# Attention pipeline of a gated cross-attention layer: four of its pieces change places

### What does this kernel compute?

```python
x = x + tanh(g_xattn[0]) * xattn(layernorm(x), ctx, ctx, mask, W_out, scale, log_C)
x = x + tanh(g_ffn[0]) * ffn(layernorm(x), W_gate, W_in, b_in, W_out, b_out)
# xattn, 16 heads of 16: u = q @ k.T * scale / sqrt(16); logits = tanh(u) * exp(log_C)
#   masked; attn = softmax(logits); out = concat(attn @ v) @ W_out.T
# ffn, 8 experts: the best 2 by x @ W_gate, weights by softmax over the two;
#   y = gelu(x @ W_in[e] + b_in[e]) @ W_out[e] + b_out[e]; the weighted sum of both
# x: (8, 256, 256); ctx: (8, 120, 256); W_in: (8, 256, 1024); W_out: (8, 1024, 256)
```

### Which lines change?

- TensorE turns the normalised rows of sequence b-2 in step b, after its scores, where it turned those of b-1 at the end of step b. The values of the first half (`values(b, 0)`) come ahead of gate and projection. Within them the weighted sums come ahead of the sums of the heads, with the same semaphore raised at the end.
- ScalarE keeps the values before it copies the turned rows, and copies these after the first exp.
- VectorE normalises the query rows of b+1 in step b (before: of b+2), right after `attend`, and takes the statistics of b+2 there too (before: of b+3, at the end).
- POOL takes the four low parts of the first expert's weights, one in each of steps 4 to 7, where VectorE took them in steps 5, 6 and 7. The reciprocal roots for the query rows are those of b+2.

```diff
--- before.py
+++ after.py
@@ -381,15 +381,32 @@
                         if choose_next and k == 0 and s == ST - 1:
                             choice(b + 1)
 
+            def first_low(piece):
+
+                c = piece % 2
+                if piece < 2:
+                    pool.wait_ge(w_in_high, 1)
+                    raw, high, low = w_in_raw[0][:, c, :], w_in_sb[0][:, 0, c, :], w_in_sb[0][:, 1, c, :]
+                else:
+                    pool.wait_ge(w_out_high, 1)
+                    half = slice(c * HP, (c + 1) * HP)
+                    raw, high, low = (w_out_raw[0][:, half, :], w_out_sb[0][:, 0, half, :],
+                                      w_out_sb[0][:, 1, half, :])
+                ins = pool.tensor_tensor(low, raw, high, ALU.subtract)
+                if piece == 3:
+                    ins.then_inc(w_split, 1)
+
             def step(b):
                 if 0 <= b - 2:
                     choice(b - 2)
+                if 4 <= b < B:
+                    first_low(b - 4)
                 if 0 <= b - 1 < B:
                     rstd(b - 1, mv2, ve2, mv2_done, ve2_done, rstd2, rstd2_done)
                 if 0 <= b - 2:
-                    send(b - 2, b + 3 if b + 3 < B else None)
-                elif b + 3 < B:
-                    rstd(b + 3, mv1, ve1, mv1_done, ve1_done, rstd1, rstd1_done)
+                    send(b - 2, b + 2 if b + 2 < B else None)
+                elif b + 2 < B:
+                    rstd(b + 2, mv1, ve1, mv1_done, ve1_done, rstd1, rstd1_done)
 
             rstd(0, mv1, ve1, mv1_done, ve1_done, rstd1, rstd1_done)
             rstd(1, mv1, ve1, mv1_done, ve1_done, rstd1, rstd1_done)
@@ -401,7 +418,6 @@
                     pool.affine_select(out=part, in_=part, compare_op=ALU.not_equal, fill=1.0,
                                        base=-(c * PH * ST + s), pattern=[[-ROWS, RG], [-ST, PH], [0, DH]],
                                        channel_multiplier=1).then_inc(sel_done, 1)
-            rstd(2, mv1, ve1, mv1_done, ve1_done, rstd1, rstd1_done)
             step(0)
 
             pool.memset(ones[:, :], 1.0).then_inc(pool_step, 1)
@@ -519,19 +535,16 @@
                                ).then_inc(xn2_t_done, 1)
 
             def step(b):
-                if b < B:
-                    bounded(b, 0)
-                if 0 <= b - 2 < B:
+                bounded(b, 0)
+                if 0 <= b - 1:
+                    keep_values(b - 1)
+                weigh(b, 0)
+                if 0 <= b - 2:
                     xn2_turned(b - 2)
-                if 0 <= b - 1 < B - 1:
-                    keep_values(b - 1)
-                if b < B:
-                    weigh(b, 0)
-                    bounded(b, 1)
+                bounded(b, 1)
                 if b + 1 < B:
                     queries(b + 1)
-                if b < B:
-                    weigh(b, 1)
+                weigh(b, 1)
                 if b == B - 1:
                     keep_values(b)
 
@@ -732,20 +745,10 @@
                 if b == 4:
                     dve.wait_ge(w_out_in[0], 16)
                     dve.tensor_copy(w_out_sb[0][:, 0, :, :], w_out_raw[0][:, :, :]).then_inc(w_out_high, 1)
-                    dve.wait_ge(w_in_high, 1)
-                if b in (5, 6):
-                    c = b - 5
-                    dve.tensor_tensor(w_in_sb[0][:, 1, c, :], w_in_raw[0][:, c, :], w_in_sb[0][:, 0, c, :], ALU.subtract)
                 if b == 7:
                     dve.wait_ge(bias_in, 32)
                     for e in range(EARLY):
                         b_in_of(e, e)
-                    dve.wait_ge(w_out_high, 1)
-                    for c in range(2):
-                        half = slice(c * HP, (c + 1) * HP)
-                        ins = dve.tensor_tensor(w_out_sb[0][:, 1, half, :], w_out_raw[0][:, half, :],
-                                                w_out_sb[0][:, 0, half, :], ALU.subtract)
-                    ins.then_inc(w_split, 1)
 
             def half_of_w_in(i, c):
                 return [w[:, bass.ds(c, 1), :].squeeze(1) for w in (w_in_raw[i], w_in_sb[i][:, 0, :, :], w_in_sb[i][:, 1, :, :])]
@@ -789,11 +792,8 @@
             low_query(0)
             dve.wait_ge(x_in[1], 16)
             stats1(1)
-            norm1(1)
             dve.memset(tail[:, :, :], 0.0).then_inc(xs_free, 1)
             dve.memset(wgt[:, :], 0.0).then_inc(y_sb_done, 1)
-            dve.wait_ge(x_in[2], 16)
-            stats1(2)
 
             def step(b):
                 if 0 <= b - 1 < B:
@@ -802,10 +802,16 @@
                     split_keys(b + 1)
                 if 0 <= b - 1 < B:
                     attend(b - 1)
+                if b + 1 < B:
+                    norm1(b + 1)
+                if b + 2 < B:
+                    if b + 2 == 2:
+                        dve.wait_ge(x_in[2], 16)
+                    if b + 2 == 4:
+                        dve.wait_ge(x_in[3], 16)
+                    stats1(b + 2)
                 if 0 <= b - 2:
                     choose(b - 2)
-                if b + 2 < B:
-                    norm1(b + 2)
                 if b + 1 < B:
                     low_query(b + 1)
                 first_weights(b)
@@ -817,12 +823,9 @@
                     invert(b)
                 if 0 <= b - 1 < B:
                     norm2(b - 1)
-                if b + 3 < B:
-                    stats1(b + 3)
 
             step(0)
             dve.wait_ge(scal_done, 2)
-            dve.wait_ge(x_in[3], 16)
             step(1)
             dve.wait_ge(consts_done, 1)
             for b in range(2, B):
@@ -1011,29 +1014,37 @@
 
             def values(b, c):
 
+                def head_sums():
+                    for p in range(PH):
+                        for s in range(ST):
+                            for r in range(RG):
+                                h = (c * RG + r) * PH + p
+                                v = (c * PH + p) * ST + s
+                                ins = pe.matmul(SV[r * ROWS:(r + 1) * ROWS, :], ones_pad[:, v, :],
+                                                probs[:, b % 2, h, s * P:(s + 1) * P], start=(v == 0), stop=(v == SUMS - 1))
+                    return ins
+
+                def weighted():
+                    for p in range(PH):
+                        for r in range(RG):
+                            h = (c * RG + r) * PH + p
+                            ins = pe.matmul(AV[r * ROWS:(r + 1) * ROWS, c * S:(c + 1) * S], vals[:, b, h, :],
+                                            probs[:, b % 2, h, :], start=(p == 0), stop=(p == PH - 1))
+                    return ins
+
                 pe.wait_ge(exp_done, 2 * b + (c + 1))
                 if c == 0:
                     pe.wait_ge(vals_in[b], 16)
+                    if b >= 1:
+                        pe.wait_ge(av_kept, b)
+                    weighted()
                     pe.wait_ge(ones_done, SUMS)
                     if b >= 1:
                         pe.wait_ge(att_done, b)
-                for p in range(PH):
-                    for s in range(ST):
-                        for r in range(RG):
-                            h = (c * RG + r) * PH + p
-                            v = (c * PH + p) * ST + s
-                            ins = pe.matmul(SV[r * ROWS:(r + 1) * ROWS, :], ones_pad[:, v, :],
-                                            probs[:, b % 2, h, s * P:(s + 1) * P], start=(v == 0), stop=(v == SUMS - 1))
-                if c == DC - 1:
-                    ins.then_inc(sums_done, 1)
-                if c == 0 and b >= 1:
-                    pe.wait_ge(av_kept, b)
-                for p in range(PH):
-                    for r in range(RG):
-                        h = (c * RG + r) * PH + p
-                        ins = pe.matmul(AV[r * ROWS:(r + 1) * ROWS, c * S:(c + 1) * S], vals[:, b, h, :],
-                                        probs[:, b % 2, h, :], start=(p == 0), stop=(p == PH - 1))
-                ins.then_inc(av_done, 1)
+                    head_sums().then_inc(av_done, 1)
+                else:
+                    head_sums().then_inc(sums_done, 1)
+                    weighted().then_inc(av_done, 1)
 
             def spread(b):
 
@@ -1092,26 +1103,21 @@
 
             def step(b):
 
-                if b < B:
-                    scores(b, 1)
-                if 0 <= b - 1 < B:
+                scores(b, 1)
+                if 0 <= b - 2:
+                    turn_xn2(b - 2)
+                if 0 <= b - 1:
                     spread(b - 1)
+                values(b, 0)
                 if 0 <= b - 2:
                     gate(b - 2)
-                if b + 1 < B:
-                    turn_queries(b + 1)
-                if 0 <= b - 1 < B:
+                turn_queries(b + 1)
+                if 0 <= b - 1:
                     project(b - 1)
-                if b < B:
-                    values(b, 0)
-                if b + 1 < B:
-                    scores(b + 1, 0)
+                scores(b + 1, 0)
```

(8 more changed lines are left out.)

### Where does the old version spend its time?

One profiled execution on the slowest core, in us unless ns is written; L12 is line 12 of the kernel. 1 busy time (PEld: TensorE's weight loads), 2 busy tenths in 40 slices (PEclk: granted clock), 3 DMA queues, 4 the chain that ended last, 5 costly groups with the idle time before them and its releaser, 6 DMA issues.

```text
span 349.2 us, 9528 instructions
## 1 busy us (share of the span) xinstructions
PE 321.7 (92%) x3364; PEld 300.7 (86%) x3364; DVE 260.8 (75%) x706; ACT 195.6 (56%) x369; POOL 139.7 (40%) x181
## 2 busy tenths in 40 slices
PE   6599998999899967999999999999999999999980
PEld 6467776767679967999999999999999999999980
DVE  2666898987798953568988798888788888975560
ACT  1798888778877250663465346535643563366330
POOL 2433378755767872131233124312332233033302
PEclk9699999999999996999999999999999999999996
DMA  6999743164239245175295293572348233223212
GB/s 174 318 298 314 234 158 104 64 224 157 93 98 318 89 95 116 20 220 146 30 256 132 70 267 61 135 229 30 62 101 261 30 62 76 43 33 61 48 15 30
DMA packets 35309, 46.03 MB, mean 132 GB/s; under 512 B 3151, under 2 KB 31055, under 8 KB 35151
## 3 DMA queue, kind: packets, MB, share of 16 engines
q1 hardware_dynamic: 24456, 30.57, 29.3%
q0 software_dynamic: 7088, 9.51, 15.0%
q10 hardware_dynamic: 3735, 5.55, 5.0%
HBM read 29.49 MB, written 16.13 MB: 131 GB/s over the span
## 4 chain that ended last, share of the span: by engine, by line
PE 68%; DVE 12%; ACT 8%; issue 4%; DMA 3%; POOL 2%; SPq 0%; DVEq 0%; POOLq 0%; ACTq 0%
PE bank L1141 28%; PE bank L1155 19%; PE bank L1162 10%; PE bank L982 4%; ACT probs L511 4%; ACT probs L501 3%; PE bank L1057 2%; PE bank L1007 2%; DVE bn L597 2%; PE bank L1025 1%; DMA x_all<-x 1%; PE bank L1045 1%; PE bank L1034 1%; DVE x_all L649 1%; DVE q_t L630 1%
## 5 line engine op out<-in xcount | busy, mean ns | idle before, releaser
L569 ACT ACTIVATE hid_parts<-bank,b_in_now 128x256 fp32r<-128x256 f32 x152 | 66.4, 509 | 113.9 <-PE bank L1141 113.9
L453 POOL DMA_INDIRECT out<-y_sb,dest_i x38 | 64.2, 1691 | 152.3 <-DVE y_sb L897 146.5
L1141 PE MATMUL bank<-xs_t,w_in_sb 128*128 128x256 f32 x912 | 111.9, 281 | 0.0
L1141 PEld LDWEIGHTS bank<-xs_t,w_in_sb 128*128 128x128 f32 x912 | 109.4, 188 | 0.0
L1155 PE MATMUL bank<-w_out_sb,hid_parts 128*128 128x256 f32 x608 | 80.4, 285 | 0.0
L1155 PEld LDWEIGHTS bank<-w_out_sb,hid_parts 128*128 128x128 f32 x608 | 75.4, 190 | 0.0
L881 DVE TENSOR_TENSOR hid_parts<-hid,hid_parts 128x512 fp32r<-128x512 f32 x76 | 50.8, 687 | 27.3 <-ACT hid L569 27.3
L569 ACT ACTIVATE hid<-bank,b_in_now 128x256 f32<-128x256 f32 x152 | 67.1, 522 | 0.0
L1162 PE MATMUL bank<-w_out_sb,hid_parts 128*128 128x256 f32 x304 | 43.6, 287 | 0.0
L1162 PEld LDWEIGHTS bank<-w_out_sb,hid_parts 128*128 128x128 f32 x304 | 40.0, 194 | 0.1
L375 POOL DMA_INDIRECT slot_rows<-pay,slot_i x32 | 36.0, 1126 | 9.7 <-issue 6.3
(11 more groups left out here) (127 smaller groups left out, 365.7 us busy)
## 6 DMA issues: line engine op xcount, KB each, us to landing
w_in_raw<-w_in SPq DMA_DIRECT2D x6, 1024.0 KB, 5.9
w_out_raw<-w_out SPq DMA_DIRECT2D x6, 1024.0 KB, 9.8
xs<-slot_rows SPq DMA_DIRECT2D x20, 260.0 KB
slot_rows<-pad SPq DMA_DIRECT2D x17, 260.0 KB, 3.3
w_in_raw<-w_in ACTq DMA_DIRECT2D x2, 1024.0 KB, 7.4
out<-x_all SPq DMA_DIRECT2D x8, 256.0 KB, 4.9
w_out_raw<-w_out ACTq DMA_DIRECT2D x2, 1024.0 KB, 7.5
keys_raw<-keys_dram SPq DMA_DIRECT2D x8, 240.0 KB, 10.2
```

What stands on the lines that cost most here:

```text
L453: pool.indirect_dma_start(out=out, out_offset=bass.IndirectOffsetOnAxis(ap=dest_i[:, s:s + 1], axis=0), in_=y_sb[:, s, :], in_offset=None, ...
L569: ins = act.activation(out[:, 2 * m + k, :], HB[m][:, k * SLOT:(k + 1) * SLOT], ACT.Gelu, bias=b_in_now[i][:, 2 * m + k:2 * m + k + 1])
L1141: ins = pe.matmul(HB[m // 2][:, (m % 2) * SLOT:(m % 2 + 1) * SLOT], w_in_sb[i][:, w_part, c, m * P:(m + 1) * P], xs_t[:, x_part, c, :], st ...
```

### How long did it take before?

| | us |
|---|---|
| median of 3 runs (lowest, highest) | 352.07 (350.81, 352.09) |
| the profiled execution's own time | 351.17 |
| its span | 349.2 |
| TensorE busy (matmul) | 321.7 (92%) |
| VectorE busy | 260.8 (75%) |
| ScalarE busy | 195.6 (56%) |
| POOL busy | 139.7 (40%) |
| mean granted TensorE clock | 0.971 |

### What did the forecast say?

The prediction took TensorE to bind attention steps after the change, with a step at about 11.2 us including VectorE's waits. From 352.1 us it took 3.2 us gain and added 2.0 us POOL loss: 350.9 us, range 347.0 to 354.0.

### What happened to the run time?

New time over old: 1.0317, so slower.

The changed kernel takes 362.31 us (median of 4 runs, 360.82 to 364.47), the kernel before, timed beside it, 352.01 us (4 runs, 350.81 to 352.09). The ratio is 1.0317 with a 95% interval of 1.0285 to 1.0349: 10.3 us slower. The profiled execution is the longest of the four (364.47 us, span 362.4 us, mean granted clock 0.953); two others have spans of 358.9 and 358.7 us at 0.967. So its trace shows about 3 us more loss than the median has.

The account below looks back on a forecast made before the run.

Parts of the forecast that it names:

- The ring opens, a step falls from 11.69 to 11.2 us: Attention from the fourth step: turned rows wanted half a step later, so five steps give 2 to 2.5 us.
- TensorE's work of 10.9 us: Attention step once the ring opens: TensorE, 12.07 us busy in 13, binds at about 10.9 us, little left to hide waits.
- the ring of ScalarE's kept values: Attention from the fourth step: ScalarE's kept values, VectorE's weight split and TensorE's row turning set a step of 11.69 us.
- VectorE loses its splits, and that shortens steps, the last by up to 1 us: Late attention steps: VectorE loses 1.13 us in two, about twice that in the last, which gains up to 1 us more.
- A low part costs 2.3 us on POOL: POOL, steps 4 to 7: each low part estimated at twice VectorE's 1.13 us, so 2.3 us, leaving no slack.
- POOL's load makes its roots late and eats two thirds of the gain: Steps 4 to 7: normalisers and sends some tenths late each; last sends release the expert loop, losing about 2.0 of 3.2 us.
- The strongest way to the other side: POOL low parts take 3.2 us each, its step grows to 13.1 us in four steps, kernel near 355 us; slower 0.23.

### Why was the prediction wrong?

I forecast 350.9 us, a small gain; measured are 362.31 us against 352.01. The main cause is two local losses that the change makes, worth 7.7 of the 10.3 us: in step 0 the first values stand ahead of the turned query rows that ScalarE waits for, and POOL's first low part runs beside a cast of VectorE and stretches it. With the turning of the query rows put back ahead of the first values in step 0 alone, the kernel took 358.23 us (4.1 us less); with the low parts put back on VectorE alone, 358.53 us (3.8 us less); with both, 354.62 us.

- **The ring opens, a step falls from 11.69 to 11.2 us: wrong.** The 11.2 us were a choice between TensorE's work of 10.9 us and the old step, as I gave the waits for gate and projection no price. I argued that rows turned half a step later leave the ring of ScalarE's kept values. They did leave that ring, but steady steps are 11.71 and 11.77 us. The normalised rows still stand on VectorE just ahead of the reciprocals of the sums, and TensorE's spread needs these; behind the spread the new order puts values, sums, gate, choice and projection one after another, up to the next residual, on which the next normalised rows depend. Values and sums of 2.0 us thus stand ahead of gate and projection, where they stood behind both. One ring of the old length took the place of the other. With both losses undone (and the splits on VectorE again) steps are 11.65 to 11.85 us, the late one 12.52 us against 11.02, and the kernel is still 2.9 us slower than before (ratio 1.0088, interval 1.0060 to 1.0116), so the shift itself gained nothing. That this ring sets the step is read from the chain of waits; the one cut of it that was tried, the reciprocals ahead of the normalised rows, made steps of 12.1 us and no gain, so a run that shows it is still missing.
- **VectorE loses its splits, and that shortens steps, the last by up to 1 us: wrong in its effect.** VectorE fell to 6.49 us busy in a step of 11.77 us, with none of it gained: it waits for gate and projection. The late step that lost a split of 2.35 us grew from 11.02 to 11.77 us.
- **A low part costs 2.3 us on POOL: right.** It took 2.34 to 2.38 us, against 1.21 us on VectorE (my 1.13 us was the part of it on the chain). The Trainium skill (GPSIMD Engine Reference, section Performance versus the Vector engine) has POOL at 1.96 times VectorE's time for an addition of two tensors; this trace agrees, with a ratio of 1.9 for the subtraction.
- **POOL's load makes its roots late and eats two thirds of the gain: there, but not the main cost.** There was no gain to eat. With the first low part made to wait until VectorE's cast was done, and all four still on POOL, a root came behind a low part in one step, which took 12.38 us, and the steps after it took 11.73 and 11.70 us: 0.7 us for the load in that trace. That kernel took 360.52 us, 2.0 us more than with the low parts on VectorE, with intervals that overlap, so by the medians the load may cost more. What I left out, and so put at nothing, is what VectorE runs beside POOL. The cast of 128x2048 grew from 1.22 to 3.93 us beside the low part of 2.35 us, TensorE waited 2.88 us for the residual behind it, and ran at a mean granted clock of 0.57 for the 7.1 us after. The residuals lost 5.1 us there in the profiled execution, 4.3 us of it gone when the low part waited for the cast; by the medians that wait gave back 1.8 us. The Trainium skill (SBUF — State Buffer, section Who interferes with whom) says that casts of VectorE which use two ports and POOL's instructions exclude each other for a whole instruction, and that the one which issues first goes first. The trace agrees as far as the cast ends 1.09 us after the low part does, about its own time alone; but the cast is recorded first, at 68.42 us against 68.91, and it is the cast that grew, so the order of the records does not say which of the two waits.
- **The start: not looked at, and so put at nothing.** I priced the change by its steady step. In step 0 there is no gate and no projection to do after the values, so "values ahead of gate and projection" there means values ahead of the turned query rows of the next sequence, which ScalarE copies before its second exp. It waited 2.92 us, its second exp came 3.1 us later, and TensorE stayed at 1.2 GHz until about 28 us, where it had left it by about 18 us. The kernel before with this order in step 0 and nothing else took 355.54 us against 351.23, 4.3 us more.
- **The strongest way to the other side, 355 us by low parts of 3.2 us on POOL: the right engine, another mechanism.** A low part took 2.35 us, and the loss came on VectorE and TensorE.

### What carries over to other kernels?

When the order of a software pipeline is changed, read its first step by itself: pieces that stand between two others in the steady step are missing there, and what was covered becomes a wait. Before work goes to POOL, look at which VectorE instructions will run beside it, not only at whether POOL has time. In this case the trace of the kernel before had the sign: a power of POOL took 1.59 us beside the cast and 0.73 us elsewhere. And when a consumer is moved off a ring, follow the producer: if it still stands ahead of something that the same chain needs, another ring of the same length takes over.

### What was not expected of the hardware?

- A VectorE cast of 128x2048 in 3.93 us in place of 1.22 us beside one POOL low part. Beside POOL's short power alone it was the other way: the cast kept its 1.22 us, and the power took 1.59 us in the kernel before and 1.48 us with the low part behind the cast, in place of 0.73. What decides which of the two waits, these runs do not settle.
- A 128x2 instruction of VectorE in 0.91 us in place of 0.14 us beside a POOL low part of 2.39 us.
- One wait of 2.88 us in the middle of attention, followed by 7.1 us at a mean granted clock of 0.57. With the query rows put back in step 0 the same wait, 2.87 us, was followed by 7.1 us at 0.76, and the step was 12.82 us in place of 13.93. The four timed runs of the changed kernel may differ by something like it: two at a clock of 0.967 took 360.82 and 361.04 us, two at 0.953 and 0.958 took 364.47 and 363.58 us. Only the longest has a trace, so where the others lost their clock is open.
